# Seven of ten gathered pairs multiplied by the queries on their way out of PSUM, in a kernel of deformable attention and experts

### Which function is being tuned?

```python
# per batch: x 256x256, ctx 120x256; H = 16 heads of HD = 16, NK = 5 samples per query and head
K, V = ctx @ Wk.T + bk, ctx @ Wv.T + bv
Qp = layernorm(x) @ Wq.T + bq
off = Qp @ Woff.T + boff                          # 80 offsets per query
ix = position(mod(ref + off + loc, lens))         # a fractional row of K and V
sk, sv = 0.5 * lerp(K, ix), 0.5 * lerp(V, ix)     # 256 x 5 samples per head
attn = softmax(sum(Qp * sk over HD) / sqrt(HD))   # over the 5 samples
x = x + (attn . sv) @ Wo.T + bo
x = x + experts(layernorm(x))                     # 8 experts, top 2, all computed and weighted
```

### Which lines change?

- For 7 of the 10 pairs (`FUSED`) VectorE reads the pair from PSUM, multiplies it by the queries and writes it to `gathered`. So that values pass unchanged, the queries are kept as `q_x`, with the query in rows of keys and 1 in rows of values (four evictions by ScalarE per batch instead of two). The other 3 pairs are copied by ScalarE as before and multiplied in place by GpSimd.
- `prod_k` is gone: scores read `gathered`, and the first loads have memory of their own.
- `fold` goes from VectorE to GpSimd.
- Rows of the offsets' weights are permuted in 5 runs instead of 11, in GpSimd's copies and in ScalarE's queue of loads. The load of `bq_sb` is the first of that queue instead of the thirteenth. GpSimd's copies wait for `woff` alone, and the clearing of `pr_part` comes later. A small activation is issued ahead of all others of ScalarE.
- Which 8 units go the direct way is chosen anew, and every moment in PLAN and DIFFER is new.

```diff
-DIRECT = (1, 4, 6, 9, 11, 14, 16, 19)
+DIRECT = (1, 3, 7, 9, 11, 15, 17, 19)
-RUNS = ((1, 0, 2, 2), (0, 1, 3, 2), (2, 1, 2, 2), (3, 2, 2, 2), (0, 0, 2, 2), (0, 3, 1, 1), (1, 1, 2, 2), (1, 4, 1, 1), (2, 0, 2, 3), (3, 0, 1, 2), (3, 3, 1, 1))
+RUNS = ((3, 0, 1, 5), (1, 0, 2, 3), (1, 1, 2, 2), (0, 0, 1, 5), (2, 0, 1, 5))
+FUSED = (0, 1, 3, 4, 6, 7, 9)
+    s[:, R_KEYS] = row % 32 < HD
+    s[:, R_VALUES] = row % 32 >= HD
...
 # GpSimd
-            pool.wait_ge(wq_loaded, 32)
+            pool.wait_ge(woff_loaded, 16)
...
-                q = q_il[b.par][:, u % HG // 2:u % HG // 2 + 1, :].broadcast_to([P, 2, Q])
-                nc.gpsimd.tensor_tensor(prod_k[:, u:u + 2, :], gathered[b.par][:, u:u + 2, :], q, ALU.mult
-                                        ).then_inc(prod_k_done, 1)
+                both = gathered[b.par][:, 2 * m:2 * m + 2, :]
+                nc.gpsimd.tensor_tensor(both, both, keyed(b, m), ALU.mult).then_inc(prod_k_done, 1)
 # ScalarE
+            act.dma_start(bq_sb[:, :], bq_col).then_inc(bq_loaded, 16)
             act.dma_start(mask_sb[:, :], mask_t).then_inc(mask_loaded, 16)
             first = 0
             for g, k, step, count in RUNS:
...
-            act.dma_start(bq_sb[:, :], bq_col).then_inc(bq_loaded, 16)
             act.dma_start(bq_il_sb[:, :], bq_il).then_inc(bq_il_loaded, 16)
...
+            act.wait_ge(first_set, 1)
+            nc.scalar.activation(first_use[:, :], first_use[:, :], ACT.Relu)
...
-                nc.scalar.activation(q_il[b.par][:, p, :], misc[1][:, p * Q:(p + 1) * Q], ACT.Identity,
-                                     bias=bq_il_sb[:, p:p + 1]).then_inc(q_done, 1)
+                for g in (2 * p, 2 * p + 1):
+                    nc.scalar.activation(q_x[b.par][:, g, :], misc[1][:, p * Q:(p + 1) * Q], ACT.Identity,
+                                         bias=bq_x_sb[:, g:g + 1], scale=rowc(R_VALUES if g % 2 else R_KEYS)
+                                         ).then_inc(q_done, 1)
 # VectorE
+            def key_out(b, n):
+
+                m = FUSED[n]
+                dve.wait_ge(gather_full, UNITS * b.n + 2 * m + 2)
+                if n == 0:
+                    dve.wait_ge(q_done, HG * (b.n + 1))
...
+                if b.has(2):
+                    dve.wait_ge(prod_v_done, PAIRS * (b.n - 2) + m + 1)
+                nc.vector.tensor_tensor(flat(gathered[b.par][:, 2 * m:2 * m + 2, :]), gather_ps[m % 2][:, :],
+                                        flat(keyed(b, m)), ALU.mult).then_inc(keyed_done, 1)
 # TensorE
                 if u % 2 == 0 and pair >= 2:
-                    pe.wait_ge(gathered_done, pair - 1)
+                    pair_out(pe, Batch((pair - 2) // PAIRS), (pair - 2) % PAIRS)
...
-                    pe.wait_ge(prod_k_done, UNITS // 2 * (b.n + 1))
+                    pe.wait_ge(prod_k_done, NP * (b.n + 1))
+                    pe.wait_ge(keyed_done, NF * (b.n + 1))
```

More of the change, by code:

```diff
@@ L44 @@
 UNITS = NK * HG
+PAIRS = UNITS // 2
 HALF = H // 2
@@ L60 @@
 VB = 4
+FUSED = (0, 1, 3, 4, 6, 7, 9)
+PLAIN = tuple(m for m in range(PAIRS) if m not in FUSED)
+NF, NP = len(FUSED), len(PLAIN)
 XB = 3
@@ L145 @@
[L145 to L160, removed]
@@ new lines @@
+    "position_modulo": -8.5, "position_below": -8.5, "position_wrap": -6.25, "position": -5.75, "position_hi": -5.25,
+    "position_rest": -5.25, "position_mid": -7, "position_low": -3.75, "context": -9.5, "context_out": -7.5,
+    "keys_values": (-6, -4), "differences": -4.75, "queries": (-2, -1.25), "queries_out": (-0.5, -0.25),
+    "spread": (1.75, 3, 5.75, 7.5, 11, 13.5, 14, 19.5), "bound": (0, 0.5, 5.5, 8.5, 9.5, 11.75, 19, 19.5),
+    "fetch": (1.75, 2.5, 3.5, 5.5, 7, 8.25, 10.25, 11.75, 11.75, 12.5, 13.5, 21.75),
@@ new lines @@
+    "relu": (1, 1.75, 3.5, 5.25, 5.25, 8, 9.5, 11.25, 12.75, 15.5, 17.25, 18),
+    "cap": (2, 4.75, 4.75, 7.25, 8, 9.25, 10.75, 12, 16.75, 17.75, 19.25, 19.5),
+    "gather": (3.25, 7, 9, 10.75, 11.25, 14.25, 14.5, 17.25, 19.75, 21.5), "gather_out": (8.25, 17.5, 20.25),
+    "times_q": (1.5, 7, 17.5), "load": -40, "store_ix": -2.25, "positions": 2, "head_weights": 41, "load_stream": 54.5,
+    "store": 110, "score": (25.5, 25.5, 25.5, 28.5), "soft_top": 27.25, "soft_less": 28, "exponentials": 29.25,
@@ L173 @@
[L173 to L190, removed]
@@ new lines @@
+        "bound": (-6.25, -2, 4.25, 4.75, 5.75, 10, 15, 18.75),
+        "fetch": (-20.75, -18, -15.5, -14.5, -12.75, -12.75, -10.25, -6.5, -6, -4.5, 4, 6.25),
+        "relu": (-4, -3, 4, 4.5, 5.75, 6.25, 8, 10, 10.75, 14.25, 14.5, 18.75),
+        "cap": (-1.25, 0.5, 4.5, 5.25, 5.75, 8.5, 9.5, 11.5, 12.5, 16.75, 19.75, 20.5),
+        "gather": (-1.75, 6, 6.5, 9, 12, 13.75, 14.25, 17.75, 18, 19.5), "gather_out": (7.75, 14, 21.75),
+        "times_q": (4, 12, 12.25), "store_ix": -44.25, "positions": -14.75, "head_weights": 31.25, "load_stream": 4.25,
@@ new lines @@
+        "store": 112.75, "score": (20.75, 23.5, 24, 24.5), "soft_top": 23.25, "soft_less": 23.5, "exponentials": 29.75,
+        "soft_total": 27.25, "soft_inverse": 28, "soft_weights": 30.25, "prob_hi": 31.5, "prob_rest": 32.5,
+        "prob_mid": 32.5, "prob_low": 34.25,
+        "weights": (36.25, 37, 38.25, 40.5, 42.25, 42.75, 43.75, 46.25, 47.5, 48.75),
+        "times_v": (36.25, 38.25, 40, 40, 42.75, 44.75, 46.5, 46.75, 49, 49.5),
+        "add_values": (32, 34, 36.75, 39, 45.25, 46.75, 50.5, 51.5), "fold": 52, "project": (53.75, 54),
@@ new lines @@
+    2: {
+        "norm_stats": -29.25, "norm": -30.5, "norm_apply": -23.25, "xn_t_out": -16.25, "xn_split": -19.5,
+        "xn_lower": -20.25, "offsets": -13.75, "position_start": -14.25, "position_turns": -13.75,
+        "position_modulo": -12.5, "position_below": -11.5, "position_wrap": -10.5, "position": -9.5,
+        "position_hi": -9.5, "position_rest": -9.25, "position_low": -3.5, "context": -15.25, "context_out": -11.25,
+        "keys_values": (-11.5, -9.25), "differences": -7.5, "queries": (-4.75, -4.5), "queries_out": (-5.75, 0),
+        "spread": (-1, 0.5, 3.75, 9.25, 9.5, 11.25, 17.5, 18.5),
+        "bound": (-0.75, 3.75, 6, 9.5, 9.75, 12.5, 16.75, 18.5),
+        "fetch": (-6.75, -6.5, -6, -4.75, 1, 1.75, 5, 6.25, 8.75, 10.25, 14, 14.25),
+        "relu": (0.5, 3.25, 4.25, 6.5, 7.5, 8.75, 9, 10, 12.75, 13.5, 18.5, 18.5),
+        "cap": (2.5, 4.75, 4.75, 6.75, 8, 9, 9.75, 10.75, 15.25, 17.5, 19, 19.5),
+        "gather": (2.5, 4.5, 6.5, 9.25, 10.75, 13, 16.5, 17.75, 19, 19), "gather_out": (8.5, 17.5, 20.25),
+        "times_q": (8.25, 14.75, 16), "load": -52.5, "store_ix": -12.25, "positions": -6.25, "head_weights": 42.25,
+        "load_stream": 46.5, "store": 110.75, "score": (23.75, 24, 25.25, 26.25), "soft_top": 25, "soft_less": 25.75,
+        "exponentials": 27, "soft_total": 26.75, "soft_inverse": 27.75, "soft_weights": 28.25, "prob_hi": 29.5,
+        "prob_mid": 32, "prob_low": 31.25,
+        "weights": (35.75, 39.5, 41.5, 42.75, 43.75, 45.25, 45.5, 47.25, 48.75, 50.5),
+        "times_v": (38, 40, 41.25, 42.25, 43.5, 44.5, 45.25, 46, 47.75, 50.75),
+        "add_values": (35.5, 37.5, 39, 41, 42.5, 44.5, 46.25, 49), "fold": 49.75, "project": (53.25, 53.25),
+        "residual": 30.25, "moe_moments": 58.75, "moe_norm": 53, "moe_apply": 60.75, "moe_transpose": 62.75,
+        "mx_t_out": 64.5, "mx_upper": 65.25, "mx_lower": 57.75, "router": 63.25, "logits_add": 62.25,
+        "logits_max": 63.5, "logits_less": 63.75, "moe_inverse": 65.5, "best": 67, "chosen": 67.25, "others": 67.75,
+        "gate": 70, "expert": (68.75, 70, 71.5, 72.5, 73.25, 76.25, 80.5, 80.75),
+        "weigh_job": (70, 72, 74, 75.5, 75.25, 77.75, 79.25, 83.5), "add_parts": (75.75, 76.5), "add_experts": 94,
+        "key_out": (5, 6.75, 10.75, 13.25, 17.75, 17.75, 20.5),
+    },
@@ new lines @@
+    3: {
+        "norm_apply": -24.75, "x_transpose": -21, "xn_upper": -16, "position_wrap": -7.25, "position_mid": -1.75,
+        "context_out": -8, "load": -43.25, "soft_weights": 29.5, "prob_rest": 33.25, "moe_stats": 56.75,
+        "moe_moments": 57, "mx_split": 61.75, "mx_upper": 68.75, "logits_max": 62.25, "moe_exponentials": 67.75,
+        "moe_inverse": 66.25, "moe_weights": 69.25,
+    },
+    4: {
+        "norm_stats": -31, "norm": -24.75, "norm_apply": -21.5, "xn_t_out": -17.75, "xn_split": -4, "xn_upper": -2.5,
+        "xn_lower": -11.5, "offsets": -13, "position_start": -12.25, "position_turns": -12, "position_modulo": -11,
+        "position_below": -8.75, "position_wrap": -8.75, "position": -6.75, "position_hi": -5, "position_rest": -6,
+        "position_mid": -4, "context": -8, "keys_values": (-6.5, -5), "differences": -2.25, "queries": (2.75, 2.75),
+        "queries_out": (1.5, 2), "spread": (1.25, 2.75, 5.5, 6.25, 11.5, 12, 14.25, 17.25),
+        "bound": (0.25, 2.25, 5, 9.5, 12, 15, 15.75, 19.5),
+        "fetch": (2.25, 2.75, 4.75, 5.75, 6.5, 6.5, 7.5, 10.5, 10.5, 10.5, 11.5, 15.75),
+        "relu": (-0.5, 0, 4.25, 7, 7.5, 8.75, 8.75, 10, 12, 12.25, 13.5, 17),
```

(101 more changed lines are left out.)

338 lines of the change are left out of this document (131 added, 207 removed).

### What did one profiled run look like?

The page is one execution under the profiler, slowest core; times in us unless marked ns, Lnnn a source line. Parts: engine busy times, 40 slices in busy tenths (PEclk is TensorE's granted clock), DMA queues, the critical chain, the costliest instruction groups (busy, mean ns, idle before and its releaser), DMA issues.

```text
span 442.8 us, 10320 instructions; the slowest of 8 cores (430.2 to 442.8 us)
## 1 busy us (share of the span) xinstructions
PE 355.8 (80%) x3056; PEld 222.1 (50%) x3056; DVE 318.2 (72%) x664; ACT 294.4 (66%) x423; POOL 266.9 (60%) x249
## 2 busy tenths in 40 slices
PE   0166375676888789987899999998999998778885
PEld 0034132442445456545566656664665665555663
DVE  1034853458579868987898898989799787988663
ACT  0023699999799989597788889699779782110110
POOL 3001096354586877756777668687598787645323
PEclk9999679997799989999999999999999999997989
DMA  7922946875768873284456742765366410100000
GB/s 191 310 101 84 310 132 190 220 225 165 254 157 191 203 235 126 66 237 160 136 140 215 220 162 79 206 198 181 105 207 216 144 56 1 35 26 24 1 25 24
DMA packets 29256, 65.93 MB, mean 149 GB/s; under 512 B 6811, under 2 KB 15803, under 8 KB 28947
## 3 DMA queue, kind: packets, MB, share of 16 engines
q1 hardware_dynamic: 28383, 65.26, 48.3%
q10 hardware_dynamic: 820, 0.02, 0.1%
HBM read 61.41 MB, written 2.49 MB: 144 GB/s over the span
## 4 chain that ended last, share of the span: by engine, by line
PE 47%; issue 16%; DVE 15%; ACT 12%; DMA 5%; ACTq 2%; DVEq 1%; POOLq 0%; SPq 0%; POOL 0%
PE expert_ps L1653 12%; PE gather_ps L1492 11%; ACT clip_r L867 4%; PE spread_ps L1473 4%; PE misc L1532 4%; ACT clip_r L873 3%; PE misc L1514 3%; DMA bq_sb<-in_bq_col 3%; DVE prod_v L1172 3%; DVE clip_d L1039 2%; PE expert_ps L1648 2%; PE spread_ps L1653 2%; ACTq L855 2%; DMA clip_r<-units_ix 2%; ACT gathered L883 2%
## 5 line engine op out<-in xcount | busy, mean ns | idle before, releaser
L796 POOL TENSOR_TENSOR prod_k<-gathered,q_il 128x512 f32<-128x512 f32 x80 | 106.0, 1334 | 40.6 <-ACT gathered L883 39.0
L867 ACT ACTIVATE clip_r<-clip_r,cons 128x1024 f32<-128x1024 f32 x96 | 109.3, 1152 | 7.6 <-DMA clip_r<-units_ix 7.6
L873 ACT ACTIVATE clip_r<-clip_r 128x1024 f32<-128x1024 f32 x96 | 100.2, 1061 | 0.9 <-ACT clip_r L867 0.4
L1039 DVE TENSOR_SCALAR clip_d<-spread_ps 128x1024 f32<-128x1024 f32 x64 | 77.8, 1216 | 25.1 <-PE spread_ps L1473 24.4
L805 POOL TENSOR_TENSOR sum_v<-sum_v,prod_v 128x512 f32<-128x512 f32 x56 | 72.4, 1304 | 26.9 <-DVE prod_v L1172 26.9
L1492 PE MATMUL gather_ps<-clip_r,dkv 128*32 128x256 f32 x768 | 62.7, 413 | 11.3 <-ACT clip_r L873 10.5
L1653 PE MATMUL expert_ps<-we_hi,mx_lo 128*128 128x512 f32 x104 | 52.5, 505 | 0.0
L883 ACT COPY gathered<-gather_ps 128x512 f32<-128x512 f32 x80 | 46.1, 582 | 9.0 <-PE gather_ps L1492 9.0
L1492 PE MATMUL gather_ps<-clip_d,dkv 128*32 128x256 f32 x512 | 42.9, 406 | 8.6 <-DVE clip_d L1039 5.4
L1473 PE MATMUL spread_ps<-pos,spread 128*128 128x256 bf16 x256 | 40.8, 284 | 7.8 <-DVE clip_d L1039 7.3
L1172 DVE TENSOR_TENSOR prod_v<-misc,gathered 128x512 f32<-128x512 f32 x56 | 38.3, 684 | 10.7 <-PE misc L1514 10.4
(11 more groups left out here) (144 smaller groups left out, 662.9 us busy)
## 6 DMA issues: line engine op xcount, KB each, us to landing
clip_r<-units_ix SPq DMA_DIRECT2D x96, 512.0 KB, 5.1
x_sb<-in_x SPq DMA_DIRECT2D x8, 256.0 KB, 6.0
gathered<-in_we SPq DMA_DIRECT2D x1, 2048.0 KB, 19.3
stream<-in_x SPq DMA_DIRECT2D x8, 256.0 KB, 5.5
out<-stream SPq DMA_DIRECT2D x8, 256.0 KB, 2.3
spread<-in_spread SPq DMA_DIRECT2D x1, 1024.0 KB, 13.0
ctx_sb<-in_ctx SPq DMA_DIRECT2D x8, 120.0 KB, 5.9
pr_part<-pr_parts SPq DMA_DIRECT2D x24, 40.0 KB, 2.7
```

Source lines behind the costliest of these rows:

```text
L796: nc.gpsimd.tensor_tensor(prod_k[:, u:u + 2, :], gathered[b.par][:, u:u + 2, :], q, ALU.mult).then_inc(prod_k_done, 1)
L867: nc.scalar.activation(clip_of(b, u), clip_of(b, u), ACT.Relu, bias=rowc(R_RAMP), scale=-1.0).then_inc(relu_done, 1)
L873: nc.scalar.activation(clip_of(b, u), clip_of(b, u), ACT.Relu, bias=1.0, scale=-1.0).then_inc(cap_done, 1)
L1039: nc.vector.tensor_scalar(clip_of(b, u), spread_ps[:, :], 0.0, 1.0, ALU.max, ALU.min).then_inc(bound_done, 1)
```

### What were the times without the change?

| | before |
|---|---|
| median of 3 runs | 443.92 us (442.98 to 444.9) |
| profiled execution, its own time | 444.39 us |
| its span on the slowest core | 442.8 us |
| TensorE busy | 355.8 us (80%) |
| VectorE busy | 318.2 us (72%) |
| ScalarE busy | 294.4 us (66%) |
| GpSimd busy | 266.9 us (60%) |
| chain that ended last | TensorE 47%, issue 16%, VectorE 15%, ScalarE 12%, DMA 5% |
| longest single waits of TensorE | 11.5 us for the load of `bq_sb`, 10.3 us for GpSimd's rows of `woff`, both in the first 24 us |

### Faster or slower?

Run time went down by 4.2%.

The changed kernel takes 425.5 us, median of four runs (423.96 to 426.5). Against the kernel before, timed beside it, the ratio is 0.958 with a 95% interval of 0.9544 to 0.9616: it is faster by 4.2%, or 18.6 us. The profiled execution took 426.5 us and its slowest core 424.9 us.

What follows compares the result with a forecast made beforehand. It took the start's chain of waits, a full ScalarE from 60 to 110 us, and a steady part with TensorE and VectorE nearly full as bounds. Sum: 443.9 - 6 - 6 - 2 + 2, about 432 us; 8 in 10 between 421 and 443.

Steps and rivals of the forecast that it cites:

- The start, 6 us: Up to the first gather: loading the queries' bias first and halving the strided loads saves 6 us.
- ScalarE, 6 us: From 60 to 110 us, where ScalarE is full: some 8 us of evictions leave it, 6 of them shortening the path.
- GpSimd, about 2 us: Steady part: GpSimd loses 56 of 80 products, 75 us, worth little by itself because GpSimd is not the limit.
- the shorter way of the last pair to the scores: Before each batch's scores: one product instead of a copy and a product, about 1.2 us less latency, mostly hidden.
- VectorE, 2 us given back: Steady part: VectorE gains 38 us of products less 5 us for the fold, leaving hardly any slack; costs some 2 us.
- The way to the other side: Whole steady part: VectorE becomes the limit, two thirds of its added 33 us on the path, 452 us; slower overall had 0.13.

### Why was the prediction right, and where its steps missed?

The prediction was 432 us, between 421 and 443; the kernel took 425.5 us, 4.2% less than before. The direction and the range hold. Of the sum's terms ScalarE's was about right, the start's about twice too large, and GpSimd's far too small. The new order of work, without which the same products made the kernel slower, stands in no term. That the range holds says little for the sum: it was 22 us wide, and the two largest moves of work stood in it as minus 2 and plus 2.

The main cause. Seven of the ten pairs no longer go through a copy on ScalarE and then a product on GpSimd, but through one VectorE instruction of 681 ns that also does the multiplication, in an order of work made for that. Both halves are needed. With the products put back on ScalarE and GpSimd in the new order the kernel took 465.6 us (1.047 of before); with the order put back and the products left on VectorE, 458.6 us (1.029). Neither half alone is faster than the kernel before. Since the order was put together from traces and not searched for in both of these, they show that these two orders do not fit the other kernel's work; how fast the kernel could be with a new order but no such products was not tried.

What the relief of each engine is worth was measured by giving an engine its old amount of work back, in instructions that nobody waits for. On GpSimd, 56 products of 1,089 ns cost 13.8 us (439.3 us; 12.2 us by the ratios to the kernel before); on ScalarE, 56 copies cost 8.4 us (433.9 us; 7.1 by ratios). With GpSimd's products back in their place between the gather and the scores, and VectorE copying, it is 457.4 us, with 12.5 us of TensorE's time spent waiting for them before the scores. So the way to the scores counts as well in this order; before the change TensorE had no such wait. Together with the 3 to 4 us of the start these costs come to more than the 18.6 us gained: the 38 us of products that VectorE took on stand against them, and the waits overlap.

Where each run lost its time, as the mean of the eight cores of its profiled execution:

| | first scores at | first to last scores | last scores to the end |
|---|---|---|---|
| before | 83.9 us | 282.8 us | 70.2 us |
| the change | 75.0 us | 278.1 us | 66.0 us |
| products on VectorE, order of before | 81.1 us | 295.6 us | 73.5 us |
| new order, products on ScalarE and GpSimd | 80.0 us | 313.5 us | 65.0 us |
| VectorE copies, GpSimd multiplies | 78.6 us | 305.1 us | 65.2 us |
| start put back | 79.7 us | 280.9 us | 64.0 us |
| 56 idle products on GpSimd | 74.0 us | 295.5 us | 65.5 us |
| 56 idle copies on ScalarE | 76.0 us | 285.2 us | 65.3 us |

TensorE's mean granted clock does not explain the gain: it was 0.954 before and 0.958 after, on the mean of the eight cores. With the new order and the products put back it was 0.927, so a part of that loss came with a lower clock.

Step by step:

- The start, 6 us. The step said that the bias vector, moved to the front of its queue, and fewer strided loads would bring the first gather 6 us forward. The transposes did start earlier, by 4.4 us on the mean of the eight cores. But TensorE then waited 6.5 to 8.2 us for the copy of the context's differences, which stands in ScalarE's new order behind pieces that were no earlier, and the first gather came no earlier than before, at 44.8 us against 43.3 (1.8 us earlier by the slowest cores). With the start alone put back the first gather came at 49.9 us instead of 44.8, and the kernel took 429.1 us, 3.6 us more than the change (3.1 by ratios, and the intervals touch). So the start's own mechanism was right and nearly of that size at the first gather, and about half of it reached the end. What the step left out is that the rest of the change puts the first gather back by more than 6 us (49.9 against 43.3 before). It also read the wait for the vector from the core where it was longest: the load took 13.3 us there and 6.5 to 10.9 us on the other seven.
- ScalarE, 6 us. The step said that from 60 to 110 us ScalarE is full and TensorE not, and that the evictions leaving it shorten the path by 6 us. ScalarE stayed full there (48.38 of 50 us), but TensorE did 38.23 us of work instead of 34.52. With the copies' work put back on ScalarE alone 7 to 8 us were lost, and TensorE's work in that stretch fell to 34.99 us. Right, and a little too small.
- GpSimd, about 2 us. The step said that 75 us less on GpSimd are worth little by themselves, because GpSimd is not the limit. The sum's minus 2 is not worked out; it can only stand for this and for the shorter way of the last pair to the scores. This is the step that failed: the same number of products put back on GpSimd, waiting for nothing, cost 12 to 14 us, all of it between the first and the last scores. Part of it is in VectorE, whose same 717 instructions went from 326.7 to 345.1 us; part is GpSimd's own later work, the sums of values above all, that comes later in its list. TensorE's waits name both: from 80 to 360 us, on the mean of the eight cores, it waited 17.2 us for VectorE instead of 11.9, and 5.5 us for GpSimd instead of 0.4. These 10 us are less than the 17 us by which the stretch between the scores grew, so the exact division stays open.
- VectorE, 2 us given back. The step put 33 us more on VectorE, with hardly any slack in the steady part. Its busy time rose by 8.5 us on the slowest cores, not 33, because the 38 us of products came together with about 22 us saved in instructions that GpSimd had been lengthening, and with the 5.4 us of the fold. (The groups' durations sum to more than the busy time, 346.8 against 318.2 us before, so the two do not balance to the microsecond.) From 210 to 260 us it rose from 43.60 to 44.95 us, not by 5. The price was sized by counting instructions at the durations of before, and those durations depended on the neighbour that was being relieved. What the products cost by themselves was not measured.
- The way to the other side, VectorE as the limit with evictions that come late, at 452 us. It did not happen in the change. It is near to what happened with the order of before, where the chain had 23% of VectorE instead of 15%, TensorE waited 27.9 us for VectorE from 80 to 360 us instead of 19.0, and the kernel took 458.6 us: the place of the products in VectorE's list decides it more than their sum. The prediction gave the new order no term of its own.

Behind the last scores 4 us more are gained (70.2 us from there to the end before, 66.0 after, on the mean of the eight cores). They belong to the new order and not to the products: every run with the new order has 62 to 67 us there on every core, the one without VectorE's products 63.4 to 65.8, and the products in the order of before have 70.1 to 75.9. Which moment of the order does it was not tried.

### What carries over to other kernels?

Idle time of an engine does not make its work free: where two engines slow each other, taking work from the one with slack shortens the instructions of the one without, so durations read before a move must not be multiplied into the sum after it. Work that moves to an engine with a fixed list needs a new list; without it a move that relieves two engines cost 2.9% here, and with a list made for it the whole change gained 4.2%. Where the eight cores are up to ten microseconds apart, as at the first gather before (38.3 to 49.0 us), a moment read from the slowest core alone can point the wrong way. To learn what an engine's load costs, give it idle instructions that nobody waits for, and compare with the same work on the path.

### What did the runs show of the hardware?

Here GpSimd's work lengthens VectorE's instructions that do not read PSUM, and not those that do. Summed over groups, on the mean of the eight cores, the first took 120.8 us in the change, 136.8 us with 56 idle products added on GpSimd and 120.0 us with 56 idle copies added on ScalarE; the second took 238.7, 238.7 and 238.9 us. A 128x256 normalization in SBUF took 755 ns on the mean with GpSimd busy 266.9 us, 403 ns with 202.5 us, and 533 ns with 56 idle products added to the latter; the 128x512 product of PSUM and SBUF took 684, 684 and 683 ns. Three points of a mean are no law: with ScalarE loaded and GpSimd as in the change the normalization took 506 ns. Nor does it hold for every instruction in SBUF: the statistics of 128x256, with one operand there, took 410, 412 and 413 ns. The Trainium skill's page "SBUF — State Buffer", section "Who interferes with whom", says that VectorE and GpSimd share one pair of ports, that it is locked for a whole instruction, and that a VectorE instruction with at most one SBUF input outside the two-port modes does not contend. This case's rows agree, with the product from PSUM at 684 and 683 ns and the statistics at 412 and 413 ns beside a lengthened normalization.

ScalarE's eviction of the queries, 128x256 from PSUM, took 472 ns with a bias for each row and 558 ns with a bias and a scale for each row. Doubling it for the new layout therefore cost 8.8 us of ScalarE's time (7.1 to 15.9 us) where the prediction had counted about 6.

The load of the bias vector, 1 KB, landed after 6.5 to 13.3 us on the eight cores as the thirteenth of its queue, and after 2.8 to 3.7 us as the first. It was also asked for earlier, at 1.1 us instead of 10.4 on the slowest cores, so its place in the queue and the load of the DMA engines at that moment were not told apart.
